# Reads of a linear attention summed by head on TensorE before one output product, in a four-layer kernel on one core

## What was changed

`read` is now the moving operand (512 columns at once), and the stationary one is a 0/1 matrix of 32 columns that sums the eight rows of each head; its result lands in one of four strips of 32 partitions of `y1_bank`. `SLOTS` says where: e = 0, 1, 2, 3 go to strips 0, 1, 0, 1, and e = 4 to 7 to strips 2, 3, 2, 3; two values of e share a strip, each filling 16 of its 32 rows and adding zero to the others. Then VectorE adds the bank to `direct` (`sum_heads`), and one product with the output weights (`attend_out`) takes the place of `attend_direct`. The value rows are permuted to match. There are six `read` buffers, not four. The orders of all engines are rearranged; the diff below shows only the part of TensorE's order about the reads of groups 2 and 3 and its end. In the whole new list, calls of `attend` with nothing between them stand in runs of 2, 4, 2 (group 0), 1, 2, 1, 2, 2 (group 1), 2, 6 (group 2) and 2, 4, 2 (group 3).

```diff
 EPS = 1e-5
 STATES = 4
-READS = 4
+READS = 6
+
+SLOTS = (0, 2, 1, 3, 4, 6, 5, 7)
+PICKED = 2 * HEADS
...
-    ("attend", (("out_b", P), ("out_w_rep", HD * P), ("out_w", P))),
+    ("attend", (("out_b", P), ("pick", 2 * PICKED), ("out_w", P))),
...
+            def sum_heads(a):
+                dve.wait_ge(attended, HD * (a + 1))
+                dve.wait_ge(direct_ready, a + 1)
+                nc.vector.tensor_tensor(direct[a % 2][:], y1_bank[:], direct[a % 2][:], ALU.add).then_inc(heads_summed, 1)
+
...
-                for j in range(NT):
-                    ins = nc.tensor.matmul(y1_bank[:, tile(j)], read[:, e % READS, tile(j)], out_w_rep_sb[:, e, :],
-                                           start=(e == 0 and j == 0), stop=False, skip_group_check=True)
-                ins.then_inc(attended, 1)
-
-            def attend_direct(a):
-                pe.wait_ge(direct_ready, a + 1)
-                for j in range(NT):
-                    ins = nc.tensor.matmul(y1_bank[:, tile(j)], direct[a % 2][:, tile(j)], out_w_sb[:],
-                                           start=False, stop=(j == NT - 1), skip_group_check=True)
-                ins.then_inc(y1_ready, 1)
+                slot = SLOTS[e]
+                nc.tensor.matmul(y1_bank[slot // 2 * PICKED:(slot // 2 + 1) * PICKED, :], pick_sb[:, slot % 2, :],
+                                 read[:, (HD * a + e) % READS, :], start=(slot % 2 == 0), stop=(slot % 2 == 1),
+                                 skip_group_check=True).then_inc(attended, 1)
+
+            def attend_out(a):
+                pe.wait_ge(heads_summed, a + 1)
+                per_tile(y1_bank, direct[a % 2], lambda j: out_w_sb).then_inc(y1_ready, 1)
 
...
+                attend_out(1)
+                replicate(2, 4)
                 sum_query(2)
+
+            def with_weights(form):
+                exact[0] = form
+                transposes(0, 2)
                 attend(2, 0)
-                replicate(2, 3)
                 attend(2, 1)
-                replicate(2, 4)
-                transposes(0, 2)
...
+                hidden(0, 1, 0)
+                transposes(1, 1)
+                hidden(0, 1, 1)
+                replicate(3, 0)
+                heads_of(1)
+                hidden(0, 1, 2)
+                gram_of(1)
+                replicate(3, 1)
+                attend(2, 2)
+                attend(2, 3)
                 attend(2, 4)
-                transposes(1, 1)
                 attend(2, 5)
...
                 attend(2, 6)
                 attend(2, 7)
+                mix(1)
+                hidden(0, 1, 3)
+                through_metric(1)
+                replicate(3, 2)
+                attend_out(2)
+                replicate(3, 3)
+                metric_out(1)
...
                 gram_of(2)
+                attend(3, 2)
                 attend(3, 3)
-                mix(2)
                 attend(3, 4)
                 attend(3, 5)
+                mix(2)
                 through_metric(2)
                 attend(3, 6)
+                attend(3, 7)
                 metric_out(2)
-                attend(3, 7)
...
                 narrow_early(1)
+                turn_back_last(0)
                 narrow_late(1)
-                turn_back_last(0)
                 turn_back_last(1)
...
-    out_rep = np.broadcast_to(out_t.reshape(HEADS, 1, HD, P), (HEADS, HD, HD, P)).reshape(P, HD, P)
-    of_values = np.arange(P).reshape(HEADS, HD).T.reshape(-1)
+    of_values = np.arange(P).reshape(HEADS, HD).T[np.argsort(SLOTS)].reshape(-1)
     rows_of = np.zeros((2, HD // 2, HEADS, HD, HEADS), np.float32)
     for e in range(HD):
-        rows_of[:, e % (HD // 2), :, e, :] = np.eye(HEADS, dtype=np.float32)
+        rows_of[:, SLOTS[e] % (HD // 2), :, e, :] = np.eye(HEADS, dtype=np.float32)
+    pick = np.zeros((P, 2, 2, HEADS), np.float32)
+    for n in range(2):
+        pick[:, n, n, :] = np.kron(np.eye(HEADS, dtype=np.float32), np.ones((HD, 1), np.float32))
```

More of the change, by code:

```diff
@@ L339, in read_state @@
                     pool.wait_ge(attended, HD * a + e + 1 - READS)
-                nc.gpsimd.tensor_tensor(read[:, e % READS, :], state[:, e % STATES, :], query[:, a * T:(a + 1) * T],
+                nc.gpsimd.tensor_tensor(read[:, (HD * a + e) % READS, :], state[:, e % STATES, :], query[:, a * T:(a + 1) * T],
                                         ALU.mult).then_inc(read_ready_pool, 1)
@@ L416, in _ @@
             inverse_std(3, 0)
+            centre_last(0)
             scale_last(0)
@@ L627, in _ @@
             high_values(0, 1)
+            first_query()
             routing(3)
@@ L630, in _ @@
             projected(4)
+            projected(5)
             round_weights(0)
[L632 to L636, removed]
             projected(6)
             projected(7)
+            high_values(1, 0)
+            sum_low_halves(0)
             projected(8)
+            high_values(1, 1)
+            projected(9)
+            projected(10)
+            sum_low_halves(1)
+            norm_out(0, 0)
             copy_proj_metric()
-            projected(9)
-            norm_out(0, 0)
-            projected(10)
             move_x1(0)
             silu_table(1)
-            round_weights(1)
+            sum_low_halves(2)
             high_values(2, 0)
+            high_values(2, 1)
             norm_out(1, 0)
             move_x2(0)
+            projected(11)
             move_heads(0)
-            projected(11)
-            high_values(2, 1)
             move_mixed(0)
-            sum_low_halves(2)
-            round_weights(2)
+            round_weights(1)
             norm_out(2, 0)
@@ L662, in _ @@
             high_product(0, 0)
+            high_product(0, 1)
             silu(0, 2)
-            high_product(0, 1)
+            high_values(3, 0)
             silu(0, 3)
+            high_product(0, 2)
+            high_values(3, 1)
+            high_product(0, 3)
             norm_out(1, 1)
+            high_gelu(0, 1, 0)
             move_x2(1)
-            high_product(0, 2)
-            high_product(0, 3)
+            whole_gelu(0, 1, 0)
             move_heads(1)
[L671 to L675, removed]
+            round_weights(2)
             high_gelu(0, 1, 1)
@@ L692, in _ @@
             whole_gelu(0, 2, 3)
+            high_x3(1)
+            narrow_out(0)
             silu(1, 0)
-            narrow_out(0)
-            high_product(1, 0)
             silu(1, 1)
@@ L698, in _ @@
             silu(1, 2)
+            high_product(1, 0)
+            silu(1, 3)
             high_product(1, 1)
+            keep_residual(1)
             high_product(1, 2)
-            silu(1, 3)
             high_product(1, 3)
@@ L736, in _ @@
             high_product(2, 3)
+            move_heads(3)
             high_gelu(2, 1, 0)
+            whole_gelu(2, 1, 0)
+            high_gelu(2, 1, 1)
             keep_residual(2)
-            whole_gelu(2, 1, 0)
             move_mixed(3)
-            high_gelu(2, 1, 1)
             whole_gelu(2, 1, 1)
@@ L887, in read_state @@
                     dve.wait_ge(attended, HD * a + e + 1 - READS)
-                nc.vector.tensor_tensor(read[:, e % READS, :], state[:, e % STATES, :], query[:, a * T:(a + 1) * T],
+                nc.vector.tensor_tensor(read[:, (HD * a + e) % READS, :], state[:, e % STATES, :], query[:, a * T:(a + 1) * T],
                                         ALU.mult).then_inc(read_ready, 1)
@@ L1050, in _ @@
             route_on(0)
+            read_state(0, 0)
             read_state(0, 1)
             scan(0, 4)
+            scan(0, 5)
+            read_state(0, 2)
+            read_state(0, 3)
+            read_state(0, 4)
+            read_state(0, 5)
+            value_steps(1)
+            scan(0, 6)
+            low_values(1, 0)
             route_on(1)
-            read_state(0, 2)
+            scan(0, 7)
+            read_state(0, 6)
+            read_state(0, 7)
+            direct_product(0)
@@ L1055, in _ @@
             route_on(2)
-            read_state(0, 3)
-            value_steps(1)
+            scan(1, 0)
+            sum_heads(0)
             route_on(3)
[L1059 to L1062, removed]
+            scan(1, 1)
             route_on(4)
-            scan(0, 7)
-            read_state(0, 5)
+            norm_sum(0, 0)
             route_on(5)
-            read_state(0, 6)
-            direct_product(0)
-            read_state(0, 7)
@@ L1070, in _ @@
[L1070 to L1073, removed]
             low_values(1, 1)
             norm_stats(0, 0)
+            read_state(1, 0)
             norm_moments(0, 0)
+            route_on(6)
+            norm_varied(0, 0)
             route_on(7)
-            norm_varied(0, 0)
-            read_state(1, 0)
             scan(1, 2)
             norm_shift(0, 0)
-            value_steps(2)
+            read_state(1, 1)
             scan(1, 3)
-            read_state(1, 1)
@@ L1085, in _ @@
-            read_state(1, 3)
             scan(1, 4)
+            scan(1, 5)
```

(201 more changed lines are left out.)

107 lines of the change are left out of this document (44 added, 63 removed).

## The program it belongs to

```python
k = sigmoid(x @ key_w.T + key_b)          # n t h d
v, q = ...                                # halves of x @ vq_w.T
upd = (1.0 - k)[..., :, None] * v[..., None, :]
_, kv = associative_scan(combine, (k[..., :, None], upd), axis=1)   # n t h d e
h = einsum('nthd,nthde->nthe', q, kv).reshape(n, t, 128)
return h @ out_w.T + out_b
# the MLP: two gated inputs 128 -> 512, two layers 512 -> 512 with gelu, one 512 -> 128
```

## The kernel as it stood

| what | before |
|---|---|
| median of 3 runs | 193.13 us |
| span of the profiled execution | 191.6 us |
| TensorE matmuls busy | 173.9 us (91%), 957 instructions |
| TensorE weight loads busy | 138.4 us (72%) |
| VectorE busy | 143.6 us (75%), 371 instructions |
| ScalarE busy | 125.0 us (65%) |
| GpSimd busy | 69.9 us (36%) |
| `attend` matmuls (32 calls, 256 records) | 32.8 us busy |
| `state` scans on VectorE (62) | 38.6 us busy |
| `read` products on VectorE (28) | 20.7 us busy |

### Its profile

One profiled execution on the slowest core, in us unless ns is written; L12 is line 12 of the kernel. 1 busy time (PEld: TensorE's weight loads), 2 busy tenths in 40 slices (PEclk: granted clock), 3 DMA queues, 4 the chain that ended last, 5 costly groups with the idle time before them and its releaser, 6 DMA issues. The chain is left out here.

```text
span 191.6 us, 2901 instructions
## 1 busy us (share of the span) xinstructions
PE 173.9 (91%) x957; PEld 138.4 (72%) x957; DVE 143.6 (75%) x371; ACT 125.0 (65%) x207; POOL 69.9 (36%) x65
## 2 busy tenths in 40 slices
PE   7779796999999999999999999999899999999940
PEld 7447483768977788898888899877678785586930
DVE  0699999999999997679979986767480674813561
ACT  3895924964838588648886561476886579885720
POOL 1020002650330572525173650352457245375520
PEclk9999999999999999999999999999999999999995
DMA  4879400210000001000000000000001000001102
GB/s 118 255 188 422 202 2 12 71 55 3 0 0 0 5 14 41 0 0 3 0 0 2 3 0 0 0 0 3 0 2 56 5 0 0 0 18 37 55 3 58
DMA packets 6704, 7.83 MB, mean 41 GB/s; under 512 B 544, under 2 KB 5664, under 8 KB 6432
## 3 DMA queue, kind: packets, MB, share of 16 engines
q1 hardware_dynamic: 6688, 7.63, 12.3%
HBM read 6.58 MB, written 1.05 MB: 40 GB/s over the span
## 5 line engine op out<-in xcount | busy, mean ns | idle before, releaser
L878 DVE TENSOR_TENSOR_SCAN state<-rep_bank,keep 128x256 f32<-128x256 f32 x62 | 38.6, 671 | 0.0
L347 POOL TENSOR_TENSOR rstd<-varied,power 128x4 f32<-128x4 f32 x15 | 16.0, 1065 | 57.1 <-DVE varied L937 57.1
L1335 PEld LDWEIGHTS y_bank<-attend_pack,read 128*128 128x128 f32 x256 | 31.4, 192 | 4.5 <-issue 2.6
L1335 PE MATMUL y_bank<-attend_pack,read 128*128 128x128 f32 x256 | 32.8, 276 | 0.7 <-DVE read L888 0.3
L585 ACT ACTIVATE hid_even_high<-c_bank,scales_pack 128x512 fp32r<-128x512 f32 x15 | 10.3, 690 | 17.8 <-PE c_bank L1430 17.8
L356 POOL TENSOR_TENSOR hid_odd_low<-hid,hid_odd_high 128x512 fp32r<-128x512 f32 x12 | 15.9, 1323 | 15.2 <-ACT hid L591 15.1
L591 ACT ACTIVATE hid<-c_bank,scales_pack 128x512 f32<-128x512 f32 x31 | 21.2, 685 | 0.0
L888 DVE TENSOR_TENSOR read<-state,query 128x512 f32<-128x512 f32 x28 | 20.7, 750 | 0.0
L1430 PE MATMUL c_bank<-hid_even_high,hidden_rounded 128*128 128x512 f32 x64 | 19.2, 411 | 0.5 <-ACT gate L574 0.5
L1430 PE MATMUL c_bank<-hid_even_low,hidden_rounded 128*128 128x512 f32 x64 | 18.7, 398 | 0.0
L1430 PE MATMUL c_bank<-hid_odd_low,hidden_rounded 128*128 128x512 f32 (+1 forms) x64 | 18.1, 391 | 0.4 <-DVE hid_odd_low L1033 0.4
(11 more groups left out here) (195 smaller groups left out, 362.0 us busy)
## 6 DMA issues: line engine op xcount, KB each, us to landing
hidden_pack<-hidden SPq DMA_DIRECT2D x2, 1024.0 KB, 10.1
xt<-x_tok SPq DMA_DIRECT2D x4, 256.0 KB, 2.7
xT_lent<-x_chan SPq DMA_DIRECT2D x3, 256.0 KB, 4.8
mlp_pack<-mlp SPq DMA_DIRECT2D x1, 768.0 KB, 7.1
out<-xT_lent SPq DMA_DIRECT2D x3, 256.0 KB, 2.3
attend_pack<-attend SPq DMA_DIRECT2D x1, 640.0 KB, 4.5
metric_pack<-metric SPq DMA_DIRECT2D x1, 448.0 KB, 5.7
xT_lent<-x_chan SPq DMA_DIRECT2D x2, 128.0 KB, 2.6
```

The lines of the kernel that those rows point to most:

```text
L347: nc.gpsimd.tensor_tensor(rstd[n][:], varied[n][:], power[:], ALU.pow).then_inc(ln_rstd[n], 1)
L878: ins = nc.vector.tensor_tensor_scan(state[:, e % STATES, at], rep_bank[e % 2][:, at], keep[:, a * T + s * SEQ:a * T + (s + 1) * SEQ], 0.0 ...
L1335: ins = nc.tensor.matmul(y1_bank[:, tile(j)], read[:, e % READS, tile(j)], out_w_rep_sb[:, e, :], start=(e == 0 and j == 0), stop=False, s ...
```

## On the chip

Run time went up by 2.4%.

The kernel became slower: 198.18 us median (197.19 to 198.58, 4 runs) against 193.02 us (192.62 to 193.46, 4 runs), ratio 1.0236 with a 95% interval of 1.0182 to 1.0289. Ratios in this document are of runs in the usual state; two of the 19 runs of the kernel before that stood beside the experiments (195.14 and 195.2 us) were slower than that.

What follows compares the result with a forecast made beforehand. TensorE was taken to bound the kernel from about 60 us on, with VectorE full before that. 193.1 - 4.9 + 1.0 gave about 189.2 us, taken as 189.3 us, range 185.5 to 193.8 us.

Steps and rivals of the forecast that it cites:

- A 512-column product costs what four 128-column ones did.: TensorE's reads: 1.10 us for a 512-column product against 1.06 us for an attend, so turning operands gains nothing by itself.
- Reads in different strips overlap by halves, so that a run of n takes n + 1 halves of 0.45 us.: TensorE's reads: one product's second half runs beside the next's first half, saving 19 halves, 8.5 us of TensorE.
- 4.9 us of the saving would reach the end, being in the stretch where TensorE is full.: Reads of groups 2 and 3, where TensorE is full: 11 halves saved, 4.9 us; the others worth little.
- The additions cost 1.0 us at the start of the MLP.: Four VectorE additions, 0.68 us each; three while VectorE is near full, 2.0 us, half passed on to the MLP's start.
- The new orders would win back a few waits.: The rearranged orders and six read buffers may win back a few waits; no size given.
- A rival named the chain and the changes between 32 and 128 columns.: Strips don't overlap, column changes cost a little, longer chain and 2.7 us VectorE work remain: 195 us; slower chance 0.15.

## Review

### Why the prediction was wrong

The forecast was 189.3 us, 3.8 us faster, and the kernel came out at 198.18 us, 5.2 us slower.

The main cause of the measured time is a wait for a transfer and a slower TensorE clock, both ahead of the MLP of group 0, and both can be undone without touching the new products. First, the new order puts a small product of the metric layer early in TensorE's list; TensorE stands at it until 15.04 us, as its weights are still in transfer, and VectorE, full in that stretch before, loses 3.35 us there. Second, TensorE later idles up to 2.9 us at a time, and its granted clock falls to half on the way to the MLP's input (0.77, 0.89 and 0.66 in the windows of 40, 50 and 60 us, 1.00 before). With the metric product moved behind later work the kernel took 195.26 us; with 31 useless products in the gaps, which kept the clock up from 40 to 70 us, 194.98 us; with both 192.62 us. The 5.6 us of both cover the loss of 5.2 us. The MLP of group 0 started 6.5 us later with the change, and 2.05 us later with both edits. The wait for the transfer is the order's doing. Whether the gaps come from the new order or from the shorter reads was not separated; the new products in the old orders took 204.02 us, so they are not free in every order either.

Point by point:

- **A 512-column product costs what four 128-column ones did.** Held nearly: alone the new read took 0.98 us where the old read took 0.89 us, so a read that stands alone is 0.09 us worse off.
- **Reads in different strips overlap by halves, so that a run of n takes n + 1 halves of 0.45 us.** The direction was right, the size was not: two took 0.99 us and four 1.00 us, less than the 1.3 and 2.2 us that the rule gives, so whole products run side by side and not only the last half of one with the first half of the next. The page TensorE: Matmul & The Clock Gate of the Trainium skill, in its Part 3 on packing small matmuls, has tiles of different columns run at the same time, with 2.38 times for three of 512 columns; here four reads took 1.00 us where four singles at 0.98 us would take 3.9 us. TensorE's busy time in the reads fell by 16.3 us (32.8 to 16.5), not by 8.5.
- **4.9 us of the saving would reach the end, being in the stretch where TensorE is full.** Of the terms that were priced, this one missed most. Behind the start of the MLP 1.3 us arrived, and 3.1 us in the kernel with both edits, though the reads there took 6.2 us less (11.35 to 5.12 us). TensorE's busy time behind that point fell by 3.6 us only, and its idle time rose by 0.5; what takes the rest isn't settled. It is not more work on VectorE (busy 92.0 us there before, 91.3 with both edits). Ahead of the MLP VectorE sets the pace (51.6 of 58.6 us busy before), and no gain from the shorter reads shows.
- **The additions cost 1.0 us at the start of the MLP.** The order of size was right. Each took 0.67 to 0.69 us, and two fall ahead of the MLP's start, 1.3 us. With both edits that start was 2.05 us late; VectorE worked 1.9 us more up to there, the two additions and one operation for group 3 (0.6 us) that the new order puts earlier, and its idle time was that of before.
- **The new orders would win back a few waits.** This is the step that failed, and that turned the sign: in place of a few waits won back the new kernel had the wait for the transfer, 2.9 us of its time, and the gaps with the slower clock, 3.2 us. It was taken as a credit without a row and stood in the sum at nothing. The whole diff, in a part that isn't printed above, moves the metric product ahead of the replicates. In the trace of before that product ran at 29.64 us, and the transfer of its weights was issued at 10.17 us and took 5.7 us, so they would be there at about 15.9 us (an estimate from these two); the products that now stand behind it ran from 14.51 us on in that trace. After the change the weights landed at 15.0 us.
- **A rival named the chain and the changes between 32 and 128 columns.** It gave 195 us and had the direction but not the cause: products into different strips do overlap (four in 1.00 us). What was missing among the rivals was a wait for a transfer, and gaps on TensorE with a lower clock for the products that follow them and lie on the path.

### What to carry to other kernels

A rearranged order is part of a change and has to be priced like one: for each entry that moves ahead, look up when its transfer lands and who stands behind it in the same list. Taking work from TensorE where it waits for VectorE showed no gain here, and where the kernel had gaps on TensorE with half the clock behind them, they cost 3.2 us; filling the gaps with products that nobody reads is a cheap test of that. Small products in separate column strips gained only in runs (0.98 us alone, 1.00 us for four), and the order has to gather them.

### What was not expected of the hardware

- Four float32 products of 32 x 512 outputs into four strips took 1.00 us together, one alone 0.98 us; a run of six, which comes back to two of the strips, took 1.89 us, and three of which two shared a strip 1.84 us. The page TensorEngine Tiling (Array Packing) of the Trainium skill, under Theoretical Speedup, has up to four times for a dimension of 32 or less; this trace comes to 3.9 (four times 0.98 over 1.00).
- From the start of a product into 32 columns to the next block it is 0.98 us, from one into 128 columns of the same length about 0.86 us when its like follows (25.71 to 26.57 us in the trace after). A change of shape, or the narrow shape itself, thus seems to cost about 0.1 us; which of the two isn't shown.
- 31 products of no use made a kernel 3.2 us faster (198.18 to 194.98 us), with the granted clock at 1.00 from 40 to 70 us in place of 0.77, 0.89 and 0.66.
